# Feed-forward stage of a four-stage attention block: x turned by the DMA transpose instead of by TensorE

**Trace summary.** The page is one execution under the profiler, slowest core; times in us unless marked ns, Lnnn a source line. Parts: engine busy times, 40 slices in busy tenths (PEclk is TensorE's granted clock), DMA queues, the critical chain, the costliest instruction groups (busy, mean ns, idle before and its releaser), DMA issues.

```text
span 3980.1 us, 63494 instructions
## 1 busy us (share of the span) xinstructions
PE 3767.7 (95%) x20700; PEld 2799.8 (70%) x20700; DVE 2724.9 (68%) x5801; ACT 2233.9 (56%) x4852; POOL 1847.6 (46%) x1905
## 2 busy tenths in 40 slices
PE   8999999999999998999999998999999979999999
PEld 6777677767777765666666766666666658888887
DVE  6666666677777777888888777888888853333334
ACT  6555555555555556777877767777777741111111
POOL 4444344344334345767767665666767631001001
PEclk9999999999999999999999999999999989999999
DMA  6666676554545466676666447776666671111000
GB/s 199 196 201 192 183 209 181 139 149 132 138 127 131 129 189 169 172 178 170 167 167 165 136 133 190 190 186 186 171 176 168 165 233 56 38 38 53 32 32 32
DMA packets 842517, 586.72 MB, mean 147 GB/s; under 512 B 611792, under 2 KB 660944, under 8 KB 841168
## 3 DMA queue, kind: packets, MB, share of 16 engines
q1 hardware_dynamic: 824400, 532.33, 50.0%
q10 hardware_dynamic: 17792, 50.33, 3.6%
HBM read 197.68 MB, written 238.55 MB: 110 GB/s over the span
## 4 chain that ended last, share of the span: by engine, by line
PE 40%; ACT 6%; DVE 6%; issue 5%; POOL 3%; DMA 3%; SPq 1%; DVEq 0%; POOLq 0%; ACTq 0%
PE psV L1529 5%; PE psT L1498 4%; PE psS L1477 3%; PE psJ L1422 3%; PE psS L1422 3%; PE psS L1424 3%; PE psS L1423 3%; PE psJ L1423 3%; PE psJ L1424 3%; POOL QS L2346 3%; PE psT L1422 2%; PE psT L1424 2%; PE psT L1423 2%; ACT PR L1805 2%; DVE PR L2001 1%
## 5 line engine op out<-in xcount | busy, mean ns | idle before, releaser
L2346 POOL TENSOR_SCALAR QS<-QK 32x1024 fp32r<-32x1024 f32 (+2 forms) x1152 | 1228.3, 1066 | 893.3 <-DVE QK L2015 434.9
L1805 ACT ACTIVATE PR<-PR,MN 128x512 f32<-128x512 f32 x1536 | 1101.5, 718 | 674.9 <-DVE MN L1997 518.1
L1997 DVE CUSTOM_DVE_ANT_0 PR<-psS,RAW 128x512 f32<-128x512 f32 x1024 | 694.2, 682 | 429.7 <-PE psS L1474 313.8
L1498 PE MATMUL psT<-ID,PR 128*128 128x128 f32 x3912 | 599.5, 276 | 95.8 <-ACT PR L1805 94.9
L1498 PEld LDWEIGHTS psT<-ID,PR 128*128 128x128 f32 x3912 | 475.8, 141 | 231.4 <-ACT PR L1805 142.3
L1529 PE MATMUL psV<-plain 128*32 128x512 f32 (+1 forms) x3072 | 510.3, 612 | 34.9 <-DMA plain<-split_rows 21.8
L1477 PE MATMUL psS<-QS 128*128 128x512 f32 x1024 | 456.8, 448 | 26.1 <-DVE PR L2001 14.0
L2001 DVE TENSOR_SCALAR_CACHE_REDUCE PR<-psS 128x512 f32<-128x512 f32 x512 | 345.3, 682 | 122.4 <-PE psS L1477 119.5
L1844 ACT ACTIVATE PR<-psS,COLS 128x512 f32<-128x512 f32 x128 | 88.3, 690 | 547.0 <-PE psS L1424 542.3
L2093 DVE COPY plain<-psT 128x512 f32<-128x512 f32 x530 | 361.2, 681 | 0.2 <-PE psT L1498 0.2
L2067 DVE CAST QK<-PR 128x512 fp32r<-128x512 f32 x128 | 59.2, 463 | 398.0 <-ACT PR L1844 352.6
(11 more groups left out here) (142 smaller groups left out, 8343.5 us busy)
## 6 DMA issues: line engine op xcount, KB each, us to landing
split_rows<-plain SPq DMA_DIRECT2D x366, 256.0 KB, 2.7
split_rows<-RAW SPq DMA_DIRECT2D x192, 256.0 KB, 2.5
x<-Y SPq DMA_DIRECT2D x96, 256.0 KB, 2.4
RAW<-x SPq DMA_DIRECT2D x96, 256.0 KB, 3.6
W<-kept ACTq DMA_DIRECT2D x12, 2048.0 KB, 11.3
Y<-x SPq DMA_DIRECT2D x96, 256.0 KB, 3.4
kept_c<-R SPq DMA_DIRECT2D x32, 512.0 KB, 3.9
kept<-ROWS SPq DMA_DIRECT2D x32, 512.0 KB, 3.6
```

Of the source, the lines that this page charges most:

```text
L1498: mm = nc.tensor.transpose(dst[:, kt * P:(kt + 1) * P], prob(st, k)[:, kt * P:(kt + 1) * P], ID[:, :])
L1805: nc.scalar.activation(prob(st, k), prob(st, k), ACT.Exp, bias=MN[:, k % 8:k % 8 + 1], scale=-1.0, accum_out=row_sums(st, SM, g)[:, qt, j: ...
L1997: nc.vector.tensor_tensor_reduce(out=prob(st, k), in0=psS[:, n % 2], in1=FB[:, k % NT], scale=-st.scale, scalar=BIG, op0=ALU.add, op1=ALU. ...
L2346: nc.gpsimd.tensor_scalar(to, pair, 1.0, 1.0, ALU.mult, ALU.mult).then_inc(stacked, 1)
```

**Starting point.**

| | before |
|---|---|
| median of 3 runs | 3976.67 us |
| range of the runs | 3975.65 to 3981.02 us |
| the profiled execution's own time | 3981.92 us |
| span of the profiled execution | 3980.1 us |
| mean granted TensorE clock | 0.99 |
| busy share over the span: PE, DVE, ACT, POOL | 95%, 68%, 56%, 46% |

**Task.**

```python
x = _ln(x + _mha(x, memory, ca_wq, ..., None), ln2_g, ln2_b)      # gives x3, (8, 512, 512)
h = jax.nn.relu(_linear(x, ff_w1, ff_b1))                         # 512 -> 2048
x = _ln(x + _linear(h, ff_w2, ff_b2), ln3_g, ln3_b)               # 2048 -> 512
```

**Patch.** For batches 1 to 7 of the feed-forward stage the transposes leave TensorE. Each 128x512 tile of x is loaded into SBUF, POOL separates the upper and lower 16-bit halves of its words into `OG`, SyncE stores both halves to DRAM (`x_rows`) and reads them back with a DMA transpose into a place in `RAW` where the halves lie interleaved again as float32. ACT copies the high part and DVE subtracts for the low part, from SBUF instead of PSUM. The two parts now have two homes: `xT` for even batches and `OT` for odd ones, so that the parts of batch b+1 are made in the middle of batch b (ACT behind ReLU 8 to 11, DVE behind hidden tile 10 to 13). The number of SBUF buffers is unchanged: `OT`, `OG` and `RAW` are homes that the attention stages used. For batch 1 the steps sit in the slot list (80 to 104). Batch 0's x is turned by TensorE as before.

```diff
@@ forward_first_pass
-        add(61 + tt if tt < 2 else 94 + 2 * tt, "LOAD_X", tt, 1)
-        add(97 + 2 * tt, "X_TURN", tt, 1)
-        add(97 + 2 * tt, "X_HI", tt, 1)
-        add(98 + 2 * tt, "X_LO", tt, 1)
+        for step, slot in zip(("F_LOAD", "F_PLANES", "F_BOUNCE", "F_FETCH", "F_HI", "F_LO"), (80, 82, 84, 88, 96, 98)):
+            add(slot + 2 * tt, step, tt, 1)
@@ build
+    x_rows = nc.dram_tensor("x_rows", (NT, P, 2, D), U16, kind="Internal").ap()
...
+        def ff_x(b):
+            return OT if b % 2 else xT
+        def planes():
+            return OG[:, :].bitcast(U16).rearrange("p (h k) -> p h k", h=2)
+        def raw_turned(tt):
+            return RAW[:, tt].rearrange("p (k t) -> p k t", k=KT)
+        def before(b, tt):
+            return NT * (b - 1) + tt
@@ SyncE
+            def f_load(b, tt):
+                if b == 1:
+                    last = sorted(n for tile, n in sent_at.items() if tile[0] == "CA")[-4:]
+                    for n in last:
+                        sp.wait_ge(bounced[n % 4], times(n))
+                else:
+                    sp.wait_ge(f_planes, before(b - 1, tt) + 1)
+                sp.dma_start(FB[:, tt], dram["x3"][b, tt * P:(tt + 1) * P, :]).then_inc(f_full[tt], 16)
+            def f_bounce(b, tt):
+                sp.wait_ge(f_planes, before(b, tt) + 1)
+                if b > 1:
+                    sp.wait_ge(f_fetched[tt], 16 * (b - 1))
+                sp.dma_start(x_rows[tt], planes()).then_inc(f_bounced[tt], 16)
+            def f_fetch(b, tt):
+                sp.wait_ge(f_bounced[tt], 16 * b)
+                if b == 1:
+                    sp.wait_ge(x_hi, tal["x_hi"].done(tal["x_hi"].n - 1))
+                else:
+                    sp.wait_ge(f_lo, before(b - 1, tt) + 1)
+                sp.dma_start_transpose(raw_turned(tt).bitcast(U16), x_rows[tt].rearrange("q h k -> (q h) k")).then_inc(
+                    f_fetched[tt], 16)
...
             def ff_inputs(b):
                 for tt in range(NT):
-                    load_x("x3", b, tt)
+                    f_load(b, tt)
+                for tt in range(NT):
+                    f_bounce(b, tt)
+                for tt in range(NT):
+                    f_fetch(b, tt)
...
             for r in range(B - 2):
+                ff_inputs(r + 2)
                 ff_stores(r)
                 ff_residuals(r + 1)
-                ff_inputs(r + 2)
@@ TensorE
-            def up(f, first=False):
+            def up(f, b, first=False):
                 n = tal["u"].next()
-                if f == 0:
+                if f == 0 and first:
                     pe.wait_ge(j_evac, tal["j"].done(tal["j"].marked(("x", NT - 1))))
+                elif f == 0:
+                    pe.wait_ge(f_lo, before(b, NT - 1) + 1)
...
-                               parts(xT, kt, slice(0, S)), kt == 0, kt == KT - 1)
+                               parts(ff_x(b), kt, slice(0, S)), kt == 0, kt == KT - 1)
...
-                for f in range(2):
-                    x_turn(2 * f)
-                    x_turn(2 * f + 1)
-                    down(NF - 2 + f)
+                for f in range(NF - 2, NF):
+                    down(f)
@@ ScalarE
+            def f_hi_part(b, tt):
+                act.wait_ge(f_fetched[tt], 16 * b)
+                if b == 1:
+                    act.wait_ge(j_full, tal["j"].done(tal["j"].marked(("OUT", NT - 1))))
+                nc.scalar.activation(ff_x(b)[:, 0, :, tt * P:(tt + 1) * P], raw_turned(tt), ACT.Copy).then_inc(f_hi, 1)
...
-            for _ in range(B - 2):
+            for b in range(1, B - 1):
                 for f in range(NF):
                     relu(f)
-                for tt in range(NT):
-                    x_hi_part(tt, xT)
+                    if 8 <= f < 8 + NT:
+                        f_hi_part(b + 1, f - 8)
@@ VectorE
+            def f_lo_part(b, tt):
+                dve.wait_ge(f_hi, before(b, tt) + 1)
+                hi, lo = (ff_x(b)[:, p, :, tt * P:(tt + 1) * P] for p in range(2))
+                nc.vector.tensor_tensor(lo, raw_turned(tt), f32(hi), ALU.subtract).then_inc(f_lo, 1)
...
-                if nxt:
-                    for tt in range(NT):
-                        x_lo_part(tt, xT)
+                    if 10 <= f < 10 + NT and b < B - 1:
+                        f_lo_part(b + 1, f - 10)
+                if b < B - 1:
                     totals()
@@ GpSimd
+            def split_rows_of_x(b, tt):
+                settle(False)
+                pool.wait_ge(f_full[tt], 16 * b)
+                if b == 1 and tt == 0:
+                    pool.wait_ge(o_lo, 1 + len(STAGES) * B * NG)
+                else:
+                    pool.wait_ge(f_bounced[(tt - 1) % NT], 16 * (b if tt else b - 1))
+                issued("planes")
+                nc.gpsimd.tensor_scalar(planes(), FB[:, tt].bitcast(U16).rearrange("p (k h) -> p h k", h=2), 1.0, 1.0,
+                                        ALU.mult, ALU.mult).then_inc(f_planes, 1)
...
-            for _ in range(B - 2):
+            for r in range(B - 2):
+                for tt in range(NT):
+                    split_rows_of_x(r + 2, tt)
                 for tt in range(NT):
                     deviation(tt, FF_EPS)
                 for tt in range(NT):
```

More of the change, by code:

```diff
@@ L96 @@
     "STORE", "LOAD_ROWS",
+    "F_LO", "F_HI", "F_PLANES", "F_LOAD", "F_BOUNCE", "F_FETCH",
     "W_TAKE", "C_TAKE", "C_KEEP", "KEEP_LOAD", "KEEP_HI", "KEEP_LO", "KEEP",
@@ L740 @@
         ('LOAD_RES', 0, None, 0): 90.5, ('LOAD_RES', 1, None, 0): 92.5, ('LOAD_RES', 2, None, 0): 96,
[L741 to L744, removed]
+        ('RES', 0, None, 0): 97, ('LOAD_RES', 3, None, 0): 97,
+        ('RES', 1, None, 0): 98.5, ('DOWN', 13, None, 0): 101,
+        ('RES', 2, None, 0): 102.5,
     },
@@ L963, in build @@
         qs_zero = sem("qs_zero")
+        f_full = [sem(f"f_full{i}") for i in range(NT)]
+        f_planes = sem("f_planes")
+        f_bounced = [sem(f"f_bounced{i}") for i in range(NT)]
+        f_fetched = [sem(f"f_fetched{i}") for i in range(NT)]
+        f_hi = sem("f_hi")
+        f_lo = sem("f_lo")
         def w_place(place, part):
@@ L1316, in fetch @@
                                        split_rows[n % 4].rearrange("q h k -> (q h) k")).then_inc(fetched[n % 4], 16)
+            def f_load(b, tt):
[19 more added lines that the diff above has]
+                    f_fetched[tt], 16)
             def run(steps, batch):
                 for step, k, st, off, at in steps:
+                    if step in ("F_LOAD", "F_BOUNCE", "F_FETCH"):
+                        {"F_LOAD": f_load, "F_BOUNCE": f_bounce, "F_FETCH": f_fetch}[step](at, k)
+                        continue
                     if step in ("BOUNCE", "FETCH"):
@@ L1657, in run @@
                     elif step == "UP":
-                        up(k, True)
+                        up(k, 0, True)
                     elif step == "DOWN":
@@ L1665, in _, with ff @@
             passes(run, settled)
-            def ff():
-                up(0)
-                up(1)
+            def ff(b):
+                up(0, b)
+                up(1, b)
                 for f in range(2, NF):
-                    up(f)
+                    up(f, b)
                     down(f - 2)
-                for f in range(2):
-                    x_turn(2 * f)
-                    x_turn(2 * f + 1)
-                    down(NF - 2 + f)
-            for _ in range(B - 2):
-                ff()
-            up(0)
-            up(1)
+                for f in range(NF - 2, NF):
+                    down(f)
+            for b in range(1, B - 1):
+                ff(b)
+            up(0, B - 1)
+            up(1, B - 1)
             for f in range(2, NF - 3):
-                up(f)
+                up(f, B - 1)
                 down(f - 2)
-            up(NF - 3)
-            up(NF - 2)
+            up(NF - 3, B - 1)
+            up(NF - 2, B - 1)
             down(NF - 5)
-            up(NF - 1)
+            up(NF - 1, B - 1)
             down_last(4)
@@ L1845, in relu @@
                                      bias=COLS[:, COL["FF"] + f:COL["FF"] + f + 1]).then_inc(h_full, 1)
+            def f_hi_part(b, tt):
[3 more added lines that the diff above has]
+                nc.scalar.activation(ff_x(b)[:, 0, :, tt * P:(tt + 1) * P], raw_turned(tt), ACT.Copy).then_inc(f_hi, 1)
             def run(steps, batch):
                 for step, k, st, off, at in steps:
-                    if step == "EXP":
+                    if step == "F_HI":
+                        f_hi_part(at, k)
+                    elif step == "EXP":
                         exponential(st, k)
@@ L2121, in pair_tile @@
                                         ALU.mult).then_inc(side_ready, 1)
+            def f_lo_part(b, tt):
+                dve.wait_ge(f_hi, before(b, tt) + 1)
+                hi, lo = (ff_x(b)[:, p, :, tt * P:(tt + 1) * P] for p in range(2))
```

(24 more changed lines are left out.)

**Estimate beforehand.** The prediction took TensorE's own queue to bound the feed-forward stage, with the added work on other engines hidden. It subtracted 12.4 us for 112 removed transposes from 3976.7, giving 3964.3 us, range 3960 to 3971.

**Effect.** About level: a run takes 0.33% less time than it did.

| | before | changed |
|---|---|---|
| median | 3977.09 us (13 runs) | 3964.55 us (13 runs) |
| range | 3969.02 to 3981.52 | 3958.34 to 3970.52 |
| ratio, with its 95% interval | | 0.9967 (0.9958 to 0.9975) |
| span of the profiled execution | 3980.1 us | 3966.7 us |
| TensorE instructions (matmuls) | 20700 | 20588 |

The time fell by 12.5 us between the medians and by 13.4 us between the spans of the two profiled executions. The 112 fewer matmuls are the 16 transposes of each of seven batches.

What follows compares the result with a forecast made beforehand.

Steps and rivals of the forecast that it cites:

- That TensorE sets the end of the stage: Feed-forward stage, 3300 to 3900 us: TensorE busy 100.00 of every 100 us, so only what leaves its queue shortens the stage.
- The size, 1.84 us a batch from the starts in the timeline, 12.4 us in all: TensorE's queue, seven batches: removing 16 transposes saves 0.92 us a block of eight, 1.84 a batch; 12.4 us taken overall.
- its two estimates, 12.9 and 12.2: Saving over seven batches: 12.9 us from 1.84 a batch, 12.2 from about 1.75 between first and last transposes.
- That the added work on the other engines stays hidden: Feed-forward batches: load, POOL split, bounce, DMA transpose, ACT copy and DVE subtraction arrive in time, with no new TensorE wait.
- The terms: Transport of x for each tile, by the nearest rows: 5.0 + about 1.04 + 2.4 + 3.2 us.
- That four tiles through one split buffer take less than 25 us: Transport of x within a batch: four tiles in series stay below 25 us, with 87 us available in each batch.
- That no wait appears at the handover or at the seam to the attention stages: Batch handovers and stage seam: no new TensorE wait, and nothing at the seam, TensorE having no idle from 3260 us on.
- The danger that was named: ACT's copy ahead of the next ReLU: a late fetch runs TensorE dry some 3 us in each of seven batches.
- the way to 3985 us: Feed-forward batches: TensorE dry 21 us against 12.4 saved, about 3985 us; chance of slower by over 0.2% was 0.04.

**Why the prediction was right, and the one step that was short.**

The main cause is shown: the 16 transposes of a batch stood in the queue of the one engine that had no idle time, and cost 1.80 us there in each of seven batches. Put back as transposes that nobody reads, they took the kernel from 3964.55 back to 3976.56 us, where the kernel before had 3977.09, and a batch from 87.04 to 88.85 us, where it had 88.84. Nothing waited for those transposes, so what counted was their time in the queue and not the handover, in which the first up product of a batch waits for its x. With twice as many of them a batch took 90.60 us.

- **That TensorE sets the end of the stage.** Right. It was busy 100.00 us of every 100 between 3300 and 3900 us, before and after, at a granted clock of 1.00. The clock did not fall even with 32 unread transposes in a batch, where the stretches from 3300 to 3500 us still show 1.00.
- **The size, 1.84 us a batch from the starts in the timeline, 12.4 us in all.** Right: 1.80 us a batch, 12.7 us in the stage, 12.5 us between the medians. The 1.84 doubled the first block of a batch (0.92); the second cost 0.89 (from 3437.91 to the first up product at 3441.52, less 2.72 for its 12 matmuls). The prediction then took 12.4 as a value between its two estimates, 12.9 and 12.2. That the medians came within 0.1 us of it is partly luck, since the interval of the ratio stands for anything from 9.9 to 16.7 us of 3977; the batch length is the firm test. The reading that mattered was to take distances between starts. The transposes' record shows 272 ns each, and 112 x 0.272 = 30 us would have been forecast from it, more than twice too much; in a stream each cost 0.109 us. The recorded 272 ns are the time from a transpose's start to its end, not what the queue loses.
- **That the added work on the other engines stays hidden.** Right. Without any of it (all batches multiplying batch 0's x) the kernel took 3962.91 us, ratio 0.9965 (0.9952 to 0.9978) beside 0.9967 (0.9958 to 0.9975), and a batch 87.04 us both times. The terms came out near the rows they were taken from: load 4.6 us for 5.0, POOL's split 1.05 for 1.04, store 2.2 for 2.4, DMA transpose 3.6 for 3.2.
- **That four tiles through one split buffer take less than 25 us.** This step was short by a little: from the first load to the landing of the last transpose it was about 27 us (issued from 3489.33; the last transpose at about 3509.09 + 3 x 1.34 = 3513.1, landing 3.6 later). Two things were left out of it. POOL still had four residual additions ahead of the first split, which so began 6.8 us after the first load was issued, not 5.0. And SyncE issues every DMA transpose behind the last store, at about 1.3 us each, so that from the first issue to the last landing it was 7.6 us and not 3.2. The rows are below. It did no harm, because a batch leaves 87 us and the copies come late: the transposes for batch 4 landed at about 3517 us, before batch 2 had ended, and ACT took the first of them at 3565.68.
- **That no wait appears at the handover or at the seam to the attention stages.** Right: batch 0 began at 3247.32 us (before 3248.03), and TensorE's waits list none in the stage. The danger that was named, a late transfer that holds up ACT and so the next ReLU, had some 49 us to spare. So the way to 3985 us, with TensorE running dry at a late copy, did not open.
- **What the prediction did not ask: whether the second home is needed.** It is not. With the DMA transpose into the one old home, made behind the last ReLU of the batch, the kernel took 3963.76 us and a batch 87.04 us; the parts were ready 3.7 us before they were read. The handover cost nothing in the kernel before either, where TensorE had no idle between its transposes and the first up product (its last matmul of batch 1 started at 3441.30 us, the first up product at 3441.52).

The changed kernel's SyncE queue and POOL in batch 2 (start, duration, line, output and input):

```profile
3489.33 1.85 SPq L1349 DMA_DIRECT2D RAW<-x  x4
3497.37 11.63 SPq L1356 DMA_DIRECT2D x_rows<-OG  x4
3509.09 5.34 SPq L1365 DMA_TRANSPOSE RAW<-x_rows  x4
```

```profile
3490.14 6.02 POOL L2336 TENSOR_TENSOR Y<-Y,ROWS 128x512 f32<-128x512 f32 x4 [30.25 <-DMA Y<-x]
3496.12 1.22 POOL L2430 TENSOR_SCALAR OG<-RAW 128x1024 uint16<-128x1024 uint16 x1
3499.53 1.05 POOL L2430 TENSOR_SCALAR OG<-RAW 128x1024 uint16<-128x1024 uint16 x1 [2.19 <-DMA x_rows<-OG]
```

Loads are issued from 3489.33; the first split starts at 3496.12, behind POOL's additions; each further split waits for the store of the one before (2.19 us in the line shown, 3.24 us for the last); the transposes are issued from 3509.09. Each of them lands after 3.3 to 4.2 us, by the answer for their line:

```profile
L1365 SPq DMA_TRANSPOSE RAW<-x_rows x28: 1233/1255/1307, 3308.1 to 3773.0; - x28
...
DMA to landing us min/median/max: 3.3/3.6/4.2
```

**What to carry to other kernels.**

Where one engine has no idle time, what leaves its queue is worth its distance between starts, not its recorded duration (here 0.109 us a transpose and not 0.272), and what the other engines take on in its place costs nothing as long as it arrives in time, which a run without it can show (here 87.04 us a batch with it and without it). A second buffer is worth nothing unless the old one makes somebody wait: compare the last read of the old data with the first read of the new, and the time that the refill takes between them (here 3430.51 and 3438.90 us, and the refill done at 3435.22). For differences of a third of a per cent, lengths of repeated pieces in one trace settle what medians of whole runs leave open.

**What the runs showed of the hardware.**

In the lines read here, DVE and POOL instructions took longer in places where they ran side by side: the subtraction 1.78 instead of 0.68 us, a split 1.22 instead of 1.05. DVE's subtraction of two SBUF tiles, and the two instructions on the hidden tile, in the changed kernel's timeline:

```profile
3490.73 1.78 DVE L2193 TENSOR_TENSOR OT<-RAW,OT 128x512 fp32r<-128x512 f32 x1
3495.10 1.34 DVE L2133 CAST QK<-PR 128x512 fp32r<-128x512 f32 x1 [2.59 <-ACT PR L1901]
3496.48 1.41 DVE L2135 TENSOR_TENSOR QS<-PR,QK 128x512 fp32r<-128x512 f32 x1
3497.80 0.68 DVE L2193 TENSOR_TENSOR OT<-RAW,OT 128x512 fp32r<-128x512 f32 x1
```

The same subtraction took 0.68 us once POOL was idle and 1.78 us beside POOL's additions (3490.14 to 3496.16), the cast 1.34 instead of 0.43 us, and POOL's first split, which ran beside DVE's work on the hidden tile, 1.22 instead of 1.05. That both operands lie in SBUF did not slow the subtraction by itself: with one of them in PSUM, in the kernel before, it took 0.69 us on average (L1944). With the DMA transpose into the one old home, the same four subtractions ran at the end of the batch, where POOL had nothing to do from 3422.84 to 3447.32 us, and took 2.49 us together (3.33 us in the first batch, where a split of POOL fell among them):

```profile
3421.71 1.13 POOL L2430 TENSOR_SCALAR OG<-RAW 128x1024 uint16<-128x1024 uint16 x1 [3.57 <-DMA x_rows<-OG]
3447.32 0.19 POOL L2343 TENSOR_TENSOR VE<-MV,CONST 128x1 f32<-128x1 f32 x1 [24.48 <-DVE MV L2031]
```

The cast was slowed in the kernel before as well: there it took up to 1.57 us beside POOL's additions (at 3677.24), with a median of 0.43. Not every overlap slowed both: at 3507.05 us in the changed kernel the subtraction took 0.68 us beside a split of POOL that took 1.58. The runs show that the slowdown comes with the overlap; what makes one engine slow the other, no run here shows. It cost nothing, since DVE was busy for 41 of 100 us and no wait of TensorE followed.
